# Where the gate weight of each expert is applied: before or after the third matmul layer

**Profile.** The page is one execution under the profiler, slowest core; times in us unless marked ns, Lnnn a source line. Parts: engine busy times, 40 slices in busy tenths (PEclk is TensorE's granted clock), DMA queues, the critical chain, the costliest instruction groups (busy, mean ns, idle before and its releaser), DMA issues.

```text
span 2455.4 us, 45212 instructions
## 1 busy us (share of the span) xinstructions
PE 2396.0 (98%) x16308; PEld 2212.2 (90%) x16308; DVE 1702.3 (69%) x2445; ACT 1616.9 (66%) x2525; POOL 416.0 (17%) x393
## 2 busy tenths in 40 slices
PE   8999779999999999999999999999999999999999
PEld 6777669999999999999999999999999999999998
DVE  5999856666666666666666666666666666666665
ACT  5777646666666666666666666666666666666665
POOL 3666430101111111111101011111111111010110
PEclk9999979999999999999999999999999999999999
DMA  5777510000000000000000000000000000000000
GB/s 165 227 235 239 176 61 27 26 18 17 17 26 26 26 26 26 26 26 26 26 26 25 18 17 17 26 26 26 26 26 26 26 26 26 26 26 17 17 10 27
DMA packets 91178, 116.16 MB, mean 47 GB/s; under 512 B 4700, under 2 KB 78856, under 8 KB 91144
## 3 DMA queue, kind: packets, MB, share of 16 engines
q1 hardware_dynamic: 91144, 115.73, 14.3%
HBM read 82.16 MB, written 33.55 MB: 47 GB/s over the span
## 4 chain that ended last, share of the span: by engine, by line
PE 86%; DVE 1%; ACT 0%; issue 0%; ACTq 0%
PE ps_y L1178 30%; PE ps_wide L171 29%; PE ps_wide L1160 26%; PE ps_t L132 1%; DVE h_lo L1065 0%; DVE h L1072 0%; PE ps_y L1226 0%; DVE z L1058 0%; ACT v L972 0%; DVE h_lo L1080 0%; ACT h_hi L986 0%; ACT h_hi L967 0%; ACT w_bc L1014 0%; ACT h L980 0%; DVE z L1048 0%
## 5 line engine op out<-in xcount | busy, mean ns | idle before, releaser
L972 ACT ACTIVATE v<-ps_wide,bn_cols 128x256 f32<-128x256 f32 x768 | 434.7, 566 | 399.0 <-PE ps_wide L1160 272.1
L980 ACT ACTIVATE h<-ps_wide,bn_cols 128x512 f32<-128x512 f32 x512 | 399.2, 780 | 328.4 <-PE ps_wide L171 328.4
L1178 PE MATMUL ps_y<-wo_lo,h_hi 128*128 128x256 f32 x2048 | 578.8, 283 | 0.0
L1178 PE MATMUL ps_y<-wo_hi,h_hi 128*128 128x256 f32 x2048 | 577.1, 282 | 1.6 <-DVE h_lo L1080 1.6
L1178 PE MATMUL ps_y<-wo_hi,h_lo 128*128 128x256 f32 x2048 | 578.3, 282 | 0.0
L1160 PE MATMUL ps_wide<-xq_hi,wq_hi 128*128 128x256 f32 x1792 | 505.9, 282 | 14.3 <-PEq L185 10.9
L1160 PE MATMUL ps_wide<-xq_lo,wq_hi 128*128 128x256 f32 x1792 | 509.5, 284 | 0.0
L1160 PE MATMUL ps_wide<-xq_hi,wq_lo 128*128 128x256 f32 x1792 | 506.8, 283 | 0.0
L1080 DVE TENSOR_TENSOR h_lo<-h,h_hi 128x1024 fp32r<-128x1024 f32 x256 | 318.2, 1243 | 241.2 <-ACT h_hi L986 241.2
L1058 DVE SCALAR_TENSOR_TENSOR z<-ps_wide,bn_cols,v 128x512 f32<-128x512 f32 x256 | 192.2, 751 | 319.3 <-PE ps_wide L1160 319.3
L171 PE MATMUL ps_wide<-h_hi,w_hi 128*128 128x512 f32 x1024 | 404.9, 395 | 2.1 <-DVE h_lo L1065 2.1
(11 more groups left out here) (131 smaller groups left out, 3018.5 us busy)
## 6 DMA issues: line engine op xcount, KB each, us to landing
x_sb<-in_x SPq DMA_DIRECT2D x32, 512.0 KB, 4.0
res<-in_x SPq DMA_DIRECT2D x32, 512.0 KB, 5.8
x1t<-x_scratch SPq DMA_DIRECT2D x32, 512.0 KB, 3.3
resb<-x_scratch SPq DMA_DIRECT2D x32, 512.0 KB, 3.3
out<-resb SPq DMA_DIRECT2D x32, 512.0 KB, 3.0
adj_sb<-in_adj SPq DMA_DIRECT2D x32, 256.0 KB, 6.1
x_scratch<-h SPq DMA_DIRECT2D x16, 512.0 KB, 4.7
x_scratch<-w_bc SPq DMA_DIRECT2D x16, 512.0 KB, 4.6
```

The source lines that it names most:

```text
L972: nc.scalar.activation(v[:, slot, :], ps_l1[:, 0, 0:H], ACT.Identity, bias=bn_cols[:, 1, cols], scale=bn_cols[:, 0, cols]).then_inc(done, 1)
L980: nc.scalar.activation(h2[:, m, :], ps_l2[:, m, :], ACT.Relu, bias=bn_cols[:, 3, cols], scale=bn_cols[:, 2, cols]).then_inc(r2_done, 1)
L1178: mm = nc.tensor.matmul(ps_y[:, b4, :], h[:, c, cols], w[:, e, c, :], start=(e == 0 and k == 0 and b4 % per_bank == 0), stop=(e == E - 1 a ...
```

**Starting point.**

| what | value |
| --- | --- |
| time, median of 3 (lowest to highest) | 2457.61 us (2456.41 to 2459.57) |
| the profiled execution: its own time, its span | 2457.19 us, 2455.4 us |
| TensorE busy (PE) | 2396.0 us, 98% |
| VectorE busy (DVE) | 1702.3 us, 69% |
| ScalarE busy (ACT) | 1616.9 us, 66% |
| GpSimd busy (POOL) | 416.0 us, 17% |
| `gate_2` on VectorE (L1072) | 256 instructions, mean 1223 ns |
| third layer on TensorE (L1178) | 6144 matmuls; 30% of the chain that ended last |

**Reference program.**

```python
def ffn(x, ...):                    # x: 128 graphs x 128 nodes x 256, after a layer norm
    feat = jnp.mean(x, axis=0)
    w = softmax(feat @ Wr + br)     # 128 nodes x 8 experts
    h = relu(bn1(einsum('bfd,edh->bfeh', x, W1) + b1))
    h = relu(bn2(einsum('bfeh,ehk->bfek', h, W2) + b2))
    y = einsum('bfeh,ehd->bfed', h, Wo) + bo
    return einsum('bfed,fe->bfd', y, w)
# layer: x = x + attention(norm(x), adj);  x = x + ffn(norm(x))
```

**Change tried.** The second-layer output goes into the split and the third layer unscaled. Each expert's third layer starts its own sum in `ps_y`, and VectorE takes it out in two halves: scaled by the gate weight of the node, which now lies along the partitions, and added to a running sum in SBUF. For expert 0 the sum starts from `bias_out` and goes to `ysum`; for the others it is `resb`, to which GpSimd has added `ysum`. The broadcast of the gate weights is gone, and the parts of the gate's computation stand at other places of steps 2 and 3 (`starts(new, 2)`, `starts(new, 3)`).

```diff
-            h2w = h2
+            ysum = x1[1]
...
-                pool.wait_ge(bias_out_done, 1)
 
                 def body(t, last):
                     pool.wait_ge(res_loaded_b, 16 * (t + 1))
-                    nc.gpsimd.tensor_tensor(resb[:, :, :], resb[:, :, :],
-                                            bias_out[:, None, :].to_broadcast([P, GB, D]),
-                                            ALU.add).then_inc(resb_done, 1)
+                    for half in range(2):
+                        g = slice(half * HB, (half + 1) * HB)
+                        pool.wait_ge(y_done, 2 * E * t + half + 1)
+                        nc.gpsimd.tensor_tensor(resb[:, g, :], resb[:, g, :], ysum[:, g, :],
+                                                ALU.add).then_inc(resb_done, 1)
...
                 def high_2(u):
-                    act.wait_ge(m2_done, uno(u) + 1)
+                    act.wait_ge(r2_done, C * (uno(u) + 1))
                     wait(act, l3_done, 2 * (uno(u) - 1))
-                    nc.scalar.activation(h2_hi[u[1] % 2][:, :, :], h2w[:, :, :], ACT.Copy).then_inc(hi2_done, 1)
+                    nc.scalar.activation(h2_hi[u[1] % 2][:, :, :], h2[:, :, :], ACT.Copy).then_inc(hi2_done, 1)
 
                 def step(t, n):
                     new, prev, old = unit(t, n), unit(t, n - 1), unit(t, n - 2)
                     if exists_unit(old):
                         relu_2(old, 1)
+                    if exists_unit(new):
+                        act.wait_ge(p1_done, uno(new) + 1)
+                        wait(act, z1_done, uno(new))
+                        copy_sum(new, 0, 0, v1_done)
                     if starts(new, 2):
                         act.wait_ge(featT_ready, 1)
                         nc.scalar.activation(featT[:, :, :], ps_t[:, 0:D].rearrange("p (c n) -> p c n", c=C),
                                              ACT.Copy, scale=1.0 / B).then_inc(featT_copied, 1)
-                    if exists_unit(new):
-                        act.wait_ge(p1_done, uno(new) + 1)
-                        wait(act, z1_done, uno(new))
-                        copy_sum(new, 0, 0, v1_done)
+                    if starts(new, 3):
+                        act.wait_ge(w_nodeT_ready, 1)
+                        nc.scalar.activation(w_nodeT[:, :], ps_t[0:E, 0:P], ACT.Copy).then_inc(w_nodeT_copied, 1)
                     if new[1] == E - 1 and exists_unit(unit(t, n + 1)):
                         tile_high(act, unit(t, n + 1)[0], 0)
                     if new[1] == 0 and exists_unit(new) and not starts(new, 0):
...
                     if exists_unit(new):
                         act.wait_ge(p4_done, uno(new) + 1)
                         copy_sum(new, 1, 0, v2_done)
-                    if starts(new, 2):
-                        act.wait_ge(neg_max_done, 1)
-                        nc.scalar.activation(e_w[:, :], logits[:, :], ACT.Exp, bias=neg_max[:, :]).then_inc(e_w_done, 1)
-                        act.wait_ge(w_rows_ready, 1)
-                        nc.scalar.activation(w_bc[:, :, :], ps_y[:, :, :].rearrange("p b (e n) -> p (b e) n", n=P),
-                                             ACT.Copy).then_inc(w_bc_done, 1)
-                        act.wait_ge(w_nodeT_ready, 1)
-                        nc.scalar.activation(w_nodeT[:, :], ps_t[0:E, 0:P], ACT.Copy).then_inc(w_nodeT_copied, 1)
+                    if starts(new, 3):
+                        act.wait_ge(bias_ready, 1)
+                        nc.scalar.activation(bias_out[:, :], ps_t[:, T:T + D], ACT.Copy).then_inc(bias_out_done, 1)
                     if exists_unit(old):
                         high_2(old)
                     if exists_unit(new):
...
                     if new[1] == E - 1 and exists_unit(unit(t, n + 1)):
                         tile_high(act, unit(t, n + 1)[0], 1)
                     if starts(new, 2):
-                        act.wait_ge(bias_ready, 1)
-                        nc.scalar.activation(bias_out[:, :], ps_t[:, T:T + D], ACT.Copy).then_inc(bias_out_done, 1)
+                        act.wait_ge(neg_max_done, 1)
+                        nc.scalar.activation(e_w[:, :], logits[:, :], ACT.Exp, bias=neg_max[:, :]).then_inc(e_w_done, 1)
                     if exists_unit(prev):
                         relu_2(prev, 0)
...
+                def low_2(u):
+                    dve.wait_ge(hi2_done, uno(u) + 1)
+                    nc.vector.tensor_tensor(h2_lo[u[1] % 2][:, :, :], h2[:, :, :],
+                                            h2_hi[u[1] % 2][:, :, :].bitcast(F32),
+                                            ALU.subtract).then_inc(lo2_done, 1)
+
+                def add_expert(u, half):
+
                     e = u[1]
-                    dve.wait_ge(r2_done, C * (uno(u) + 1))
-                    nc.vector.tensor_tensor(h2w[:, :, :].rearrange("p c (b n) -> p (c b) n", n=N),
-                                            h2[:, :, :].rearrange("p c (b n) -> p (c b) n", n=N),
-                                            w_bc[:, e:e + 1, :].to_broadcast([P, C * GB, N]),
-                                            ALU.mult).then_inc(m2_done, 1)
-
-                def low_2(u):
-                    p = u[1] % 2
-                    dve.wait_ge(hi2_done, uno(u) + 1)
-                    nc.vector.tensor_tensor(h2_lo[p][:, :, :], h2w[:, :, :], h2_hi[p][:, :, :].bitcast(F32),
-                                            ALU.subtract).then_inc(lo2_done, 1)
-
-                def out_add(t, half):
-
                     g = slice(half * HB, (half + 1) * HB)
-                    dve.wait_ge(l3_done, 2 * E * t + 2 * E - 1 + half)
-                    dve.wait_ge(resb_done, t + 1)
-                    nc.vector.tensor_tensor(resb[:, g, :], ps_y[:, g, :], resb[:, g, :],
-                                            ALU.add).then_inc(out_done, 1)
+                    if e == 0:
+                        if starts(u, 0):
+                            dve.wait_ge(bias_out_done, 1)
+                        wait(dve, resb_done, 2 * u[0])
+                    if e == 1:
+                        dve.wait_ge(resb_done, 2 * u[0] + half + 1)
+                    dve.wait_ge(l3_done, 2 * uno(u) + half + 1)
+                    dst = ysum if e == 0 else resb
+                    old = bias_out[:, None, :].to_broadcast([P, HB, D]) if e == 0 else resb[:, g, :]
+                    nc.vector.scalar_tensor_tensor(out=dst[:, g, :], in0=ps_y[:, g, :], scalar=w_node[:, e:e + 1],
+                                                   in1=old, op0=ALU.mult, op1=ALU.add).then_inc(y_done, 1)
 
                 def feature_mean():
                     dve.wait_ge(acc_done, 1)
...
                     nc.vector.tensor_scalar(feat[:, :], feat_sum[:, :], mean_sum[:, :], None,
                                             ALU.subtract).then_inc(feat_done, 1)
 
-                def gate_softmax():
+                def gate_logits():
                     dve.wait_ge(logits_ready, 1)
                     nc.vector.tensor_tensor(logits[:, :], ps_t[:, T:T + E], br_sb[:, :],
                                             ALU.add).then_inc(logits_done, 1)
                     dve.wait_ge(logits_done, 1)
                     nc.vector.tensor_reduce(neg_max[:, :], logits[:, :], AX_X, ALU.max,
                                             negate=True).then_inc(neg_max_done, 1)
+
+                def gate_weights():
                     dve.wait_ge(e_w_done, 1)
                     nc.vector.reduce_sum(e_sum[:, :], e_w[:, :], AX_X).then_inc(e_sum_done, 1)
                     dve.wait_ge(e_sum_done, 1)
...
                     done = unit(t, n - LEAD)
                     if exists_unit(prev):
                         sum_1(prev)
-                    if starts(new, 2):
-                        gate_softmax()
-                        dve.wait_ge(w_bc_done, 1)
-                    if exists_unit(old):
-                        gate_2(old)
+                    if starts(new, 3):
+                        gate_weights()
                     if new[1] == 0 and exists_unit(new) and not starts(new, 0):
                         tile_low(dve, new[0], 2)
                     if new[1] == E - 1 and exists_unit(unit(t, n + 1)):
...
                         low_1(prev)
                     if starts(new, 1):
                         feature_mean()
-                    if done[1] == E - 1 and exists_unit(done):
-                        out_add(done[0], 0)
+                    if exists_unit(done):
+                        add_expert(done, 0)
                     if exists_unit(old):
                         low_2(old)
                     if exists_unit(new):
                         sum_2(new)
                     if new[1] == E - 1 and exists_unit(unit(t, n + 1)):
                         tile_low(dve, unit(t, n + 1)[0], 1)
-                    if done[1] == E - 1 and exists_unit(done):
-                        out_add(done[0], 1)
+                    if starts(new, 2):
```

(48 more changed lines are left out.)

**After the run.** The edit hardly moved the run time (-0.44%).

| | before | after |
| --- | --- | --- |
| median (lowest to highest), same chip | 2458.14 us (2456.41 to 2459.57), 6 runs | 2447.03 us (2446.49 to 2447.42), 6 runs |
| ratio, 95% interval | | 0.9956 [0.9944, 0.9968] |
| profiled execution: time, span | 2457.19 us, 2455.4 us | 2447.04 us, 2445.1 us |
| TensorE / VectorE busy | 2396.0 / 1702.3 us | 2390.8 / 1699.4 us |

What follows compares the result with a forecast made beforehand. The prediction took TensorE's matmuls to bound the second stage, with gains only at the gate and the end: 2457.6 - 7.7 + 0.5 - 1.2 = 2449.2 us. Predicted 2449 us, range 2444 to 2454.

Steps and rivals of the forecast that it cites:

- in the steady state nothing changes: Second stage, 256 units: TensorE's matmuls stay as they are and set about 8.2 us per unit; change 0 us.
- in one unit of eight the sum would start 0.35 us late: Where the gap before the sum is 0.38 us; TensorE has about 1.8 us of matmuls first, so no wait.
- The residual rows: Second expert's input: the rows land some 4 us before they are needed.
- the second-layer products of the gate's step start 7.7 us earlier: At the gate, only high and low pass follow the feature copy: start near 334.1 instead of 341.77 us.
- the broadcast's 3.56 us: At the gate in the old kernel: time TensorE takes to build the broadcast weights, before its further waits.
- the softmax and bias give back 0.5 us in the next step: Step after the gate's: the softmax and bias moved there cost about 0.5 us.
- the end loses the multiplication, 1.2 us: At the end, the chain leading to TensorE's wait of 1.6 us loses the multiplication: 1.2 us gained.
- The rival, 0.06 us more per unit and 2465 us: All 256 units: new waits and additions hold TensorE 0.06 us each, 15 us in all; chance of slower 0.08.
- the two new waits per unit: TensorE, every unit: they are for work finished long before, so no cost expected.

**Why the prediction was right, and where its steps missed.**

**The main cause.** The kernel became 11.1 us faster (2458.1 to 2447.0 us) because the gate's computation no longer stands in TensorE's way in the second to fourth step of the expert stage: 9.25 us of the 10.3 us between the two traces are gained between the second and the fifth of 256 units, 1.08 us behind the last one, and 0.01 us in the 251 units between. In the old kernel TensorE built the broadcast weights there and then waited through their copy, the multiplication and the low pass (VectorE's subtraction that makes the low part); in the new one TensorE waits for no result of the softmax ahead of the second-layer products. Putting the whole gate computation back into the new kernel, with its old places and the broadcast, took it to 2453.9 us, 6.9 us more; taking the multiplication out of the old kernel took it to 2453.4 us, 4.5 us less. So the two kernels are brought within 0.5 us of each other from either side, and the gate's places and broadcast with the multiplication are about the whole. The three are not independent shares: each moves TensorE's clock too.

**Predicted: in the steady state nothing changes.** Right, and shown from both sides. The old kernel without its 256 multiplications and the new one with 384 of its additions cut to one column (VectorE 198 us less busy) both take 2072.68 us for these 251 units, and both originals take the same within 0.01 us. TensorE's matmuls set the pitch. The prediction said that in one unit of eight the sum would start 0.35 us late and that nobody would wait for it: it starts 0.19 us late (the lead over the old kernel falls from 9.25 to 9.06 us at every eighth sum) and the lead is back at the next. VectorE's timeline of the new kernel (start us, us, instruction, idle before) shows where the additions went:

```profile
1315.93 1.23 DVE L1061 SCALAR_TENSOR_TENSOR h_lo<-z,h_hi 128x1024 fp32r<-128x1024 f32 x1 [1.64 <-ACT h_hi L965]
1317.07 0.75 DVE L1084 SCALAR_TENSOR_TENSOR resb<-ps_y,w_node,resb 128x512 f32<-128x512 f32 x1
1318.28 1.23 DVE L1067 TENSOR_TENSOR h_lo<-h,h_hi 128x1024 fp32r<-128x1024 f32 x1 [0.47 <-ACT h_hi L984]
...
1320.09 0.74 DVE L1084 SCALAR_TENSOR_TENSOR resb<-ps_y,w_node,resb 128x512 f32<-128x512 f32 x1
```

The multiplication's time has become idle time in front of the low pass (1.64 us), and each addition sits in a gap that was idle before. The residual rows, too, were ready 3.9 us before the second expert needed them (GpSimd's halves end at 1338.48 us, the addition starts at 1342.34), as predicted.

**Predicted: the second-layer products of the gate's step start 7.7 us earlier.** They started 7.78 us earlier, at 333.99 us. The chain was the one named: feature copy, high pass 1.06 us, low pass 1.24 us.

**What that step left out: the clock.** The prediction read the broadcast's 3.56 us as its size. The same 16 matmuls took 1.90 us in a kernel where the granted clock was 1.00; in the old kernel it was 0.50 for most of them. That did not hurt the sum, as the broadcast went away with the clock it had. But the sum had no term for the products behind the gate, which shrank from 4.38 to 3.05 us (2.79 us at full clock), because in the new kernel's trace the clock stays at 1.00 from there on. This is the largest miss of the sum, 1.33 us. That the clock is a cause and no bystander is shown by one run: with the gate at its old places and without the broadcast the kernel took 2451.7 us; with 15 useless matmuls in TensorE's two waits it took 2449.2 us, and in its trace the bias products took 0.69 instead of 1.22 us and the second-layer products 2.80 instead of 4.51 us. How large the clock's share is between the old kernel and the new one is read from one trace of each, and not shown by a run of its own.

**Predicted: the softmax and bias give back 0.5 us in the next step.** They gave back 0.92 us: from the first third layer to the second-layer products of step 3 it is 5.57 instead of 4.65 us, 0.11 us for the transposition, 0.62 us for the bias products, and 0.19 us for slower third-layer matmuls right behind them (1.63 instead of 1.44 us).

**Predicted: the end loses the multiplication, 1.2 us.** 1.08 us. The multiplication was worth 1.26 us there, and the new addition in front of the last low pass took 0.18 us back. The two ends of the chain of waits, before:

```profile
2444.53 1.24 DVE h L1072
...
2445.80 1.07 ACT h_hi L986
...
2446.89 1.24 DVE h_lo L1080
...
2448.16 3.15 PE ps_y L1178 x24
```

and after:

```profile
2434.42 1.44 PE ps_y L1176 x12
...
2435.88 0.75 DVE resb L1084
2436.63 1.14 DVE h_lo L1067
...
2437.82 3.15 PE ps_y L1176 x24
```

**What was not seen at all.** In step 4 of the old kernel the low pass took 3.32 instead of 1.23 us, beside GpSimd's addition of the bias, and TensorE waited 0.8 us for it; from the fourth sum to the fifth the stretch is 1.06 us longer than in the new kernel, with what followed the wait. In the new kernel this meeting cost GpSimd time, not VectorE. The loss hung on the multiplication: in the old kernel without it GpSimd's addition took 2.40 instead of 3.39 us, the low pass 2.34 us, TensorE did not wait, and the stretch was 0.98 us shorter.

The sum as measured: 7.78 + 1.33 - 0.92 + 1.06 + 1.08 = 10.3 us, where the prediction had 7.7 - 0.5 + 1.2 = 8.4 us. Two gains, 2.4 us together, were missing in it, and two of its terms were 0.5 us too good together, so the misses cancelled in part. The time of 2447.0 us lies in the predicted range of 2444 to 2454 us, 2 us below the likeliest case. The rival, 0.06 us more per unit and 2465 us, did not come: the two new waits per unit cost TensorE nothing that 251 units show.

What stays open: how the clock's level falls out in each execution. In the traces at hand it was low for the broadcast and the products behind it, for one of the two, or for neither; behind a wait of about 1.6 us ahead of the gate it fell in two of them and not in a third. Kernels with long waits at the gate spread more (2452.4 to 2456.4 us without the multiplication) than the new one (2446.5 to 2447.4 us). No trace shows where the 0.8 us lie by which the medians differ more than the two traces.

**What to carry to other kernels.**

When one engine is busy 98% of the span, line up one instruction per unit in both traces before pricing anything: here it shows at once that 251 of 256 units do not move, and that the whole effect sits in the start and the end. A one-time computation in the middle of a full pipeline deserves its cuts: with the gate's work spread over two steps, each result asked for later in the program, and neither broadcast nor multiplication, the stretch around it took 9.25 us less. A wait on TensorE is paid twice where its clock falls behind it, so read the granted clock in the windows around it, and take no matmul's duration from a stretch at half clock as its size.

**What the runs showed of the hardware.**

- 16 matmuls of 128x128 in fp32 took 3.80 us at a granted clock of 0.50 throughout (the kernel after with places and broadcast back), 3.56 us in the kernel before, at 0.50 for most of them, and 1.90 us at 1.00 (with the broadcast's work alone back); 12 of 128x512 took 4.51 us with the clock mostly at 0.50, and 2.79 us at 1.00.
- In the kernel with the gate at its old places the granted clock fell to 0.50 behind TensorE's wait of 1.5 us and was back at 1.00 only near 341 us, although TensorE was at work again from 335.2 us on; with the same wait filled by useless matmuls the trace shows it at 1.00 from 328 to 348 us, and the kernel was 2.5 us faster for doing more. A wait of 1.58 us in another kernel (with the broadcast's work alone back) left the clock at 1.00.
- A VectorE operation with two SBUF inputs beside one of GpSimd that had begun first: 3.32 instead of 1.23 us in the kernel before, where GpSimd's took 3.39 us, and 2.34 us in the same kernel without the multiplication, where it took 2.40 us. The 512 scaled additions of the new kernel, with `ps_y` in PSUM as one input, took 0.74 or 0.75 us each, also the some 60 of them that ran beside a GpSimd instruction.
- Two more waits per unit on TensorE, on semaphores long satisfied, cost nothing measurable: 0.00 us per unit over 251 units.
